# A routed expert layer whose tile loop is split into two phases, with two tables of tiles

## The diff under test

The first 48 tiles (`SURE`) are taken from a first table that counts only full tiles of groups 0 to 6. The last group's eight row scatters are issued one after every third tile scatter, the second table gives the other 24 tiles. The hit matrices are built in the first eight steps of the tile loop and summed after it. Two squares for each group are put into the attention loop of ScalarE, and VectorE's `route_normalize` (it writes `xr`) moves behind `probs_T(g, 2)` (it copies PT) and the keys.

```diff
+SURE = 2 * (B - GB) * S // 128 - E0
@@ sync
+            sp.wait_ge(Z["sent0"], 16 * B)
+            sp.wait_ge(Z["sent1"], 16 * (B - 2 * GB))
+            sp.wait_ge(Z["tab_step"], SURE_KNOWN)
+            for n in range(RING):
+                load(n, n)
+            load_ring(0)
             ...
             for reg in tail_regs:
                 row = sp.snap(reg, min_val=0, max_val=E0 * CAP - 128)
                 sp.dma_start(sent_rows[ds(row, 128), :], zeros[:]).then_inc(Z["tail_done"], 16)
+            with sp.Fori(RING, SURE - RING, RING) as i:
+                load_ring(i)
             sp.wait_ge(Z["tail_done"], 16 * E0)
-            sp.wait_ge(Z["sent0"], 16 * B)
-            sp.wait_ge(Z["sent1"], 16 * B)
+            sp.wait_ge(Z["sent7"], 16 * 2 * GB)
             sp.wait_ge(Z["tab_done"], 1)
-            for n in range(RING):
-                load(n, n)
-            with sp.Fori(0, TILES - RING, RING) as i:
+            with sp.Fori(SURE - RING, TILES - RING, RING) as i:
+                load_ring(i)
             ...
+            sp.wait_ge(Z["cnt_ps"], 1)
@@ tensor
+            pe.wait_ge(Z["ahead_step"], GB * (NG - 1))
+            mm(pb[5][:, 0, 0:E0], ones_b[:], ahead[:, 0, :], start=True, stop=True).then_inc(Z["cnt_a"], 1)
             routed_T(NG - 1); gates(NG - 1)
             ...
-            for g in range(NG):
-                pe.wait_ge(Z["hit_done"], g + 1)
-                for b in range(g * GB, g * GB + GB):
-                    last = mm(pb[7][:, 0, b:b + 1], hits[:, b * S:(b + 1) * S], ones_b[:, 0:1], start=True, stop=True)
-            last.then_inc(Z["cnt_ps"], 1)
-            pe.wait_ge(Z["tab_done"], 1)
+            pe.wait_ge(Z["tab_step"], SURE_KNOWN)
             ...
-            with pe.Fori(RING, TILES - RING - BODY + 1, BODY) as i:
+            with pe.Fori(RING, SURE - 2 * BODY, BODY) as i:
+                tiles(i)
+            pe.wait_ge(Z["tab_done"], 1)
+            with pe.Fori(SURE - 2 * BODY + RING, TILES - RING - BODY + 1, BODY) as i:
+                tiles(i)
             ...
+            pe.wait_ge(Z["hit_done"], NG)
+            for b in range(B):
+                last = mm(pb[5][:, 0, b:b + 1], hits[:, b * S:(b + 1) * S], ones_b[:, 0:1], start=True, stop=True)
+            last.then_inc(Z["cnt_ps"], 1)
@@ scalar, attention(g, ...)
                 if q is not None:
                     stage(q, 1 - half)
+                    square(2 * q); square(2 * q + 1)
@@ gpsimd
+            def send_part(n, half, signal):
+                pool.indirect_dma_start(sent_rows, ...).then_inc(Z[signal], 16)
-            for p in range(NG - 3, NG):
+            for p in range(NG - 3, NG - 1):
                 send(p, p % 2)
+            mark(NG - 1, 1)
             for i in range(TILES):
                 scatter(i, i % BODY)
+                if i % 3 == 1 and i < 3 * 2 * GB:
+                    send_part(i // 3, 1, "sent7")
@@ vector, attention(g, ...)
                 if q is not None:
                     newton(q, 3)
+                probs_T(g, 2)
+                if following:
+                    keys(g + 1); keys_rest(g + 1)
+                if q is not None:
                     route_normalize(q)
-                if following:
-                    keys(g + 1)
-                probs_T(g, 2)
-                if following:
-                    keys_rest(g + 1)
@@ vector, after the groups
+            def spread_table(n_tiles, to, weights, n): ...   # five steps over n_tiles x 7
+            def tiles_in(compare, add, n): ...               # three steps, one of 8 x 32
+            def sure_table():                                # 13 steps, for 48 tiles
+                dve.wait_ge(Z["cnt_a"], 1)
+                ...
             route_normalize(q)
+            sure_table()
             gates(q)
             ...
-            # 15 steps and one more for 72 tiles
+            # 21 steps and one more for the other 24 tiles, with what the first 48 used taken off
             ...
-            for g in range(NG):
+            def hit(g):
                 tt(hits[...], iota[...], ends[...], ALU.is_equal).then_inc(Z["hit_done"], 1)
-            dve.wait_ge(Z["cnt_ps"], 1)
-            ts(bound[:], pb[7][:, 0, 0:B], 1.0, None, ALU.min).then_inc(Z["bound_done"], 1)
             ...
             for at in range(BODY):
                 tile_step(at, at)
+                hit(at)
             ...
+            dve.wait_ge(Z["cnt_ps"], 1)
+            ts(bound[:], pb[5][:, 0, 0:B], 1.0, None, ALU.min).then_inc(Z["bound_done"], 1)
```

More of the change, by code:

```diff
@@ L128, in build @@
         counts, tails = sb("counts", [128, E0]), sb("tails", [128, E0])
+        taken, used = sb("taken", [128, E0]), sb("used", [128, E0])
         tail_rows = sb("tail_rows", [128, E0], I32)
@@ L190, in build @@
             st_r ra_done ve_r_done ln_r_done r_r_done nt_r rstd_r_done xr_done xrT_ps xrT_sb gate_ps gate_sb stage_done
-            both_done dif_done pos_ps place_done mine_done slotf_done slot_done sent0 sent1 ahead_step
-            cnt_all tab_step tab_done tail_done zeros_done xtT_ps xtT_sb h_ps sig_done g_pre g_done w_now y_ps yt_done
+            both_done dif_done pos_ps place_done mine_done slotf_done slot_done sent0 sent1 sent7 ahead_step
+            cnt_a cnt_all tab_step tab_done tail_done zeros_done xtT_ps xtT_sb h_ps sig_done g_pre g_done w_now y_ps yt_done
             odds_done halves_step held row_marks token_rows_done trash_done bk_done row_to_done ye_in0 ye_in1 y_acc y_acc2
@@ L204, in build @@
         done_rows = nc.dram_tensor("done_rows", (SPARE + 2 * B * S, D), F32).ap()
+        SURE_KNOWN, TAILS_KNOWN = 13, 16
         block = stack.enter_context(nc.Block())
@@ L244, in _, with load, load_ring @@
                 load_ctx(g + 1, 1); load_mask(g + 1)
+            def load(i, at):
+                row = sp.value_load(tile_row[0:1, ds(i, 1)], min_val=0, max_val=E0 * CAP - 128)
+                sp.dma_start(xt[:, at, :], sent_rows[ds(row, 128), :]).then_inc(Z[f"xt_in{at}"], 16)
+            def load_ring(i):
+                for at in range(RING):
+                    sp.wait_ge(Z["xtT_ps"], i + at + 1)
+                    sp.wait_ge(Z["row_to_done"], i + at + 1)
+                    load(i + at + RING, at)
+            sp.wait_ge(Z["sent0"], 16 * B)
[4 more added lines that the diff above has]
+            load_ring(0)
             tail_regs = [sp.alloc_register(f"tail_row{e}") for e in range(E0)]
             sp.wait_ge(Z["trash_done"], 2)
-            sp.wait_ge(Z["tab_step"], 3)
+            sp.wait_ge(Z["tab_step"], TAILS_KNOWN)
             sp.load(tail_regs, tail_rows[0:1, 0:E0])
@@ L252, in _ @@
                 sp.dma_start(sent_rows[ds(row, 128), :], zeros[:]).then_inc(Z["tail_done"], 16)
+            with sp.Fori(RING, SURE - RING, RING) as i:
+                load_ring(i)
             sp.wait_ge(Z["tail_done"], 16 * E0)
-            sp.wait_ge(Z["sent0"], 16 * B)
-            sp.wait_ge(Z["sent1"], 16 * B)
+            sp.wait_ge(Z["sent7"], 16 * 2 * GB)
             sp.wait_ge(Z["tab_done"], 1)
-            def load(i, at):
-                row = sp.value_load(tile_row[0:1, ds(i, 1)], min_val=0, max_val=E0 * CAP - 128)
-                sp.dma_start(xt[:, at, :], sent_rows[ds(row, 128), :]).then_inc(Z[f"xt_in{at}"], 16)
-            for n in range(RING):
-                load(n, n)
-            with sp.Fori(0, TILES - RING, RING) as i:
[L266 to L269, removed]
+            with sp.Fori(SURE - RING, TILES - RING, RING) as i:
+                load_ring(i)
             for at in range(RING):
                 sp.wait_ge(Z[f"yt_out{at}"], 16 * (TILES // RING))
+            sp.wait_ge(Z["cnt_ps"], 1)
             def fetch(g, half):
@@ L538, in _, with tiles @@
                 tile_step(at, at, e[at + 1])
-            with pe.Fori(RING, TILES - RING - BODY + 1, BODY) as i:
+            def tiles(i):
                 e = experts_of(i - 2, BODY + 4)
@@ L756, in square @@
             def square(n):
+                if n == 0:
+                    act.wait_ge(Z["ctxn_in"], 16)
                 act.wait_ge(Z["sq_done"], n)
@@ L800, in _ @@
                     tokens(g + 2)
-            act.wait_ge(Z["ctxn_in"], 16)
             odds_of(NG - 2); route_norm(NG - 1)
-            for n in range(4):
+            for n in range(14, 20):
                 square(n)
             routed_T(NG - 1)
-            for n in range(4, 10):
+            for n in range(20, 26):
                 square(n)
             odds_of(NG - 1); stage(NG - 1, 1)
-            for n in range(10, B):
+            for n in range(26, B):
                 square(n)
@@ L841, in tile_step @@
                     weights(i + 2, at, e)
-            act.wait_ge(Z["tab_done"], 1)
+            act.wait_ge(Z["tab_step"], SURE_KNOWN)
             act.wait_ge(Z["experts_in"], 16 * 4)
@@ L850, in _, with tiles @@
                 tile_step(at, at, e[at])
-            with act.Fori(BODY, TILES - BODY, BODY) as i:
+            def tiles(i):
```

(73 more changed lines are left out.)

## What the kernel has to compute

```python
x = x + _L0_xattn_ref(ctx, _layernorm(x), mask, mask, ...)   # 8 heads of 16
x = x + _L0_ffn_ref(_layernorm(x), Wg, W1, W2, W3)           # the routed experts
x = x + _L1_xattn_ref(_layernorm(x), ctx, patch_lens, ...)   # depooling
x = x + _L1_ffn_ref(_layernorm(x), choice_w, w1, w2)

# _L0_ffn_ref
gate_out = x @ Wg.T
top_v, top_i = top_k(gate_out, 2)
probs = softmax(top_v)
for e in range(8):
    w_e = sum(probs * (top_i == e))
    h1, h2 = x @ W1[e].T, x @ W2[e].T          # 256 wide
    out += ((h1 * sigmoid(h1) * h2) @ W3[e].T) * w_e
```

## The kernel as it stood

| | |
|---|---|
| median of 3 runs | 602.58 us (599.94 to 603.51) |
| the profiled execution, its own time | 600.47 us |
| its span | 598.6 us |
| its mean granted TensorE clock | 0.877 |

### Profiler output for the unedited kernel

One profiled execution on the slowest core, in us unless ns is written; L12 is line 12 of the kernel. 1 busy time (PEld: TensorE's weight loads), 2 busy tenths in 40 slices (PEclk: granted clock), 3 DMA queues, 4 the chain that ended last, 5 costly groups with the idle time before them and its releaser, 6 DMA issues.

```text
span 598.6 us, 13682 instructions
## 1 busy us (share of the span) xinstructions
PE 459.1 (77%) x3871; PEld 368.3 (62%) x3872; DVE 398.0 (66%) x1376; ACT 330.3 (55%) x1131; POOL 160.2 (27%) x182
## 2 busy tenths in 40 slices
PE   0379998998988952159889999946395928999997
PEld 0135664665665741148878888912194917999996
DVE  3726778868878766827777777858557356556652
ACT  0247987967868654926655666623481314545443
POOL 1000000623514437715555555610150000000000
PEclk9998999988989995559999999965588557999999
DMA  7895101202201001212222222234000000000001
GB/s 223 276 328 177 42 19 54 73 28 74 74 24 36 18 24 50 80 42 76 75 74 76 75 75 71 68 123 149 27 1 2 0 1 1 20 28 25 18 18 36
DMA packets 38919, 40.06 MB, mean 67 GB/s; under 512 B 5728, under 2 KB 31456, under 8 KB 38752
## 3 DMA queue, kind: packets, MB, share of 16 engines
q1 hardware_dynamic: 34528, 30.61, 17.6%
q0 software_dynamic: 4352, 8.99, 4.5%
HBM read 27.98 MB, written 11.61 MB: 66 GB/s over the span
## 4 chain that ended last, share of the span: by engine, by line
PE 44%; DVE 6%; issue 3%; ACT 2%; DMA 2%; POOL 2%; SPq 0%; DVEq 0%; ACTq 0%
PE lower L510 12%; PE upper L517 5%; PE lower L629 5%; PE upper L645 5%; PE upper L654 3%; PE lower L618 3%; PE lower L592 2%; PE lower L563 2%; POOL sent_rows L981 1%; PE lower L310 1%; PE lower L496 1%; PE upper L578 1%; PE upper L577 1%; PE lower L637 1%; DVE pick L1480 1%
## 5 line engine op out<-in xcount | busy, mean ns | idle before, releaser
L711 ACT ACTIVATE P<-lower,nm 128x128 f32<-128x128 f32 x256 | 91.4, 420 | 9.1 <-DVE nm L1130 8.8
L510 PE MATMUL lower<-xtT,P 128*128 128x128 f32 x576 | 79.0, 281 | 11.8 <-DVE gl L1427 11.2
L1000 POOL DMA_INDIRECT done_rows<-yt,row_to x72 | 69.7, 968 | 67.4 <-DVE yt L1435 65.1
L510 PEld LDWEIGHTS lower<-xtT,P 128*128 128x128 f32 x576 | 72.0, 196 | 13.7 <-DVE gl L1427 12.1
L711 ACT ACTIVATION_READ_ACCUMULATOR P<-lower,nm 128x1 f32 x256 | 66.7, 261 | 0.0
L824 ACT ACTIVATE sig<-lower 128x256 f32<-128x256 f32 x72 | 27.7, 384 | 51.6 <-PE lower L510 51.6
L1130 DVE TENSOR_REDUCE nm<-lower 128x8 f32<-128x1024 f32 x32 | 39.1, 1222 | 17.7 <-PE lower L364 17.7
L1425 DVE TENSOR_TENSOR gl<-sig,lower 128x256 f32<-128x256 f32 x72 | 30.3, 421 | 28.7 <-ACT sig L824 22.1
L517 PE MATMUL upper<-W3T,gl 128*128 x288 | 48.0, 290 | 1.3 <-DVE gl L1427 0.7
L959 POOL TENSOR_TENSOR xs<-xs,bo 128x512 f32<-128x512 f32 x8 | 10.2, 1280 | 142.5 <-PE lower L364 120.1
L834 ACT ACTIVATE P<-W12T 128x512 f32 x72 | 45.4, 632 | 0.0
(11 more groups left out here) (256 smaller groups left out, 1106.0 us busy)
## 6 DMA issues: line engine op xcount, KB each, us to landing
xt<-sent_rows SPq DMA_DIRECT2D x72, 65.0 KB, 1.9
ctx<-in_ctx SPq DMA_DIRECT2D x1, 4096.0 KB, 20.5
Kq<-done_rows SPq DMA_DIRECT2D x8, 512.0 KB, 3.9
ctxT<-in_ctxT SPq DMA_DIRECT2D x4, 512.0 KB, 5.8
mask_rows<-in_mask_rows SPq DMA_DIRECT2D x8, 256.0 KB, 2.8
V<-in_ctxT SPq DMA_DIRECT2D x4, 512.0 KB, 3.8
W12T<-in_W12T SPq DMA_DIRECT2D x1, 2048.0 KB, 9.9
out<-xs SPq DMA_DIRECT2D x8, 256.0 KB, 2.3
```

The lines of the kernel that those rows point to most:

```text
L510: last = mm(pb[2 + at % 2][:, c, :], W_now[:, at % 2, c, :], xtT[:, at % 2, :], start=True, stop=True)
L711: last = do(P[:, b % 2, h, :], pb[2 * (b % 2) + h // 4][:, h % 4, :], ACT.Exp, bias=nm[:, b % 2, h:h + 1], accum_out=sums[:, b, h:h + 1])
L1000: pool.indirect_dma_start(done_rows, bass.IndirectOffsetOnAxis(ap=row_to[:, at:at + 1], axis=0), yt[:, at % RING, :], None).then_inc(Z[f"y ...
```

## Forecast, written ahead of the run

One engine's order of work was taken to bind twice: GpSimd's scatters before the experts, VectorE's late PT copy in attention. 602.6 - 12.2 - 8 + 3.5 + 0.5 = 586.4 us; predicted 586 us, range 577 to 595.

## Measured

Change in run time: -3.2%.

| | before | after |
|---|---|---|
| median | 601.8 us (599.94 to 603.51, 4 runs) | 582.23 us (581.72 to 584.09, 4 runs) |
| ratio, with its 95% interval | | 0.9681 (0.9643 to 0.9720) |
| profiled execution, its own time | 600.47 us | 581.72 us |
| its span | 598.6 us | 579.9 us |
| mean granted TensorE clock | 0.877 | 0.894 |

The account below looks back on a forecast made before the run.

Parts of the forecast that it names:

- the first main term: Start of the tile loop: the first 48 tiles need only the rows of groups 0 to 6, so it starts 12.2 us earlier.
- the second: Attention loop: with xr behind PT and the keys, PT is copied sooner; 1.3 us in each of six groups, 8 us.
- The hit matrices cost 3.5 us in the first eight tiles: First eight tiles: 4.90 us of VectorE work in eight pieces, where VectorE is nearly as full as TensorE, adds 3.5 us.
- The late scatters cost 0.5 us among the tile scatters: GpSimd in the tile loop: eight late scatters, about 1.27 us each, go between 24 scatters of expert rows, adding 0.5 us.
- the slow case: Reordering gives nothing, scatters hold back 24 tiles by 0.4 us each, hits cost 4.9 us, tail stores 3 us: about 608 us.
- The counting matmuls at the end hide: End of the tile loop: they hide behind the landing of the last scatter and the reload of its rows.

## Looking back

### Why the prediction was right, and which of its terms were off

The forecast was 586 us, 577 to 595; measured were 582.23 us against 601.8, a ratio of 0.9681 (0.9643 to 0.9720). Direction and the first main term held; the second came out near its size for another reason than the forecast's. The gain of 19.6 us has two causes: TensorE's first expert tiles need seven groups' scattered rows instead of eight (13.1 us in the profile), and VectorE frees TensorE sooner in each attention group (8.8 us, net of what the change puts into ScalarE's loop). About half of what the second cause brings is TensorE's clock, which the forecast did not have: that its size came out right is luck. So is it that two smaller errors in the tile loop nearly cancel: 3.5 us forecast for the hit matrices that did not come, and 2.3 us for the stores of zeros that came and were not in the sum. The stages of the two profiles add up to 18.7 us: -0.2 - 8.8 - 13.1 + 2.6 + 0.1 + 0.6 + 0.1.

- *The tile loop starts 12.2 us earlier, because the first 48 tiles wait for one group's scatters fewer.* Right: 13.1 us. The last scatter on the path went from 255.33 to 233.16 us (8.8 us of that come from the attention loop), and the loop followed it. The transpose at 261.65 us that the forecast took for the first tile's is the second's, which changes nothing in the difference. With the attention order put back the same stretch was 11.9 us shorter than before. The cause is read from the chain of waits; two tables without the shorter wait were not run. With the eight late scatters put in one go ahead of the loop the kernel took 584.1 us, a ratio of 0.9691 against 0.9681: the first tiles no longer wait for them, and they fit into the 11.6 us in which GpSimd was idle.
- *The attention order brings 1.3 us in six groups, 8 us, after what later xr and two squares take.* The net was 8.8 us, but out of two terms that were each mis-sized. The order brings more: made alone in the kernel before, it shortened the groups' stretch by 11.4 us (the kernel took 587.5 us, ratio 0.9773 with 0.9712 to 0.9834); undone in the new kernel it cost 10.8 us (593.0 us). The forecast counted only that PT is copied 1.8 us sooner in each group, of which it let 1.3 us survive; TensorE's wait did fall by 1.7 us, from 2.21 to 0.47. It did not count that the matmuls behind the wait ran at a lower granted clock: a pair took 2.07 us and takes 1.12 without it, the four after it took 1.06 and now take 0.60, and the granted clock of the middle groups rose from 0.91 to 0.96 up to 1.00, its level of 2.4 GHz. A group fell from 23.8 to 21.7 us. One group shows the wait alone, the one between the second and the third update of xs: TensorE waited 2.06 us in it before, but the clock stayed full, and with the order alone changed it gained 1.0 us (22.3 to 21.4), where the next four gained 2.2 to 2.5. By that estimate the clock is 5.4 of the 11.4 us.

  Against that stand the squares, which the forecast thought mostly hidden in ScalarE's idle time: they cost about 2.5 us, as the stretch from the first update of xs to GpSimd's marks for group 5 takes 147.8 and 147.9 us with them, at the full clock, and 145.3 without. Without the clock the whole term would by these estimates have been about 3.5 us (11.4 - 5.4 - 2.5), not 8.

  The Trainium skill, TensorE: Matmul & The Clock Gate, in the section on psum-queue depth-cycling, tells of a kernel in which short idle spells between groups of matmuls make the clock go back and forth between its two levels, with a cost paid between the bursts. This trace agrees that the clock falls and comes back once in each of four groups; the cost that it shows lies in the matmuls behind the wait, 0.95 us in one pair after 2.21 us of waiting.
- *The hit matrices cost 3.5 us in the first eight tiles.* This is the step that failed: at most 0.3 us. From the first to the seventh sigmoid both kernels took 11.5 us, and 11.2 with the matrices moved behind the loop. The forecast took VectorE, nearly as full as TensorE, for binding in those tiles. But the first two of those steps took about 2 us each, with TensorE's granted clock at 0.50 and 0.71, and the matrices went where VectorE waited for the sigmoid: the idle time that the sigmoid ended, before the product that needs it, fell from 22.1 to 19.1 us over the loop. Moved behind the loop they do show: 585.9 us, with the stretch from the last sigmoid to the first result rows at 12.6 us instead of 9.6.
- *The late scatters cost 0.5 us among the tile scatters.* 0.2: from the eighth sigmoid to the last 111.6 us before, 111.8 after.
- *SyncE's stores of zeros* stood in the forecast only as part of the slow case, at 3 us, and not in the sum. They cost 2.3 us in the changed kernel's profile: issued in one run of 4.9 us between tile loads, they let the ring of four buffers run dry, and TensorE waited 1.94 us for the ninth tile. Issued earlier in one run they cost no less (a wait of 2.65 us at the fifth tile, 583.4 us, the eighth sigmoid 16.4 us after the first instead of 15.3); one after every second load they cost nothing (13.0 us, against 12.9 before the change).
- *The counting matmuls at the end hide.* Right: 0.1 us up to the first result rows. Behind it the stretch of the picks became 0.6 us longer, in all kernels with the new end of the loop. No run looked into that.

The forecast gain was 16.2 us (12.2 + 8 - 3.5 - 0.5), that of the profiles is 18.7. The 2.5 us between them are 0.9 from the start of the loop, 0.8 from the attention net, 1.4 from inside the loop (2.6 us where 4.0 were forecast: almost nothing for the hit matrices, and 2.3 for the stores of zeros) and 0.2 from the start of the program, less 0.8 at the end.

The parts do not add up exactly. The order alone took off 14.8 us, everything else without the order 9.3, both together 19.6. Not all of that is interaction: the profile of the order alone began its loop 2.7 us earlier for no reason in the change, and the last attention group took anything from 21.3 to 25.4 us from one profile to another. How much of the remainder is real was not settled.

### What to carry to other kernels

Where TensorE waits about 2 us in every turn of a loop, price the wait together with the matmuls behind it and look at their durations: where they were near double here, removing the wait brought the clock back too (23.8 to 21.5 us a group); where they were not, it brought 1.0 us. When a list is consumed in order, let the first consumers wait only for the producers that they need; where the late ones were issued made no difference here beyond the noise (584.1 and 582.2 us). And an issuing engine that feeds a ring should not be given a long run of other transfers: here one after every second load cost nothing, and eight in a row emptied four buffers.

### What the runs showed of the hardware

The same wait is followed by either clock. TensorE was idle for 1.83 us late in the last attention group, and the next sixteen matmuls took 0.64 us in the changed kernel and 1.08 in the one whose late scatters go first, with the same instructions on TensorE. The group took 21.3 us in one and 25.2 in the other, and so about 4 us of such a profile are not the kernel's doing. The Trainium skill, TensorE: Matmul & The Clock Gate, says in the section on what is actually happening that the point at which the clock changes varies from run to run of one kernel. The two profiles are of two kernels; the four runs of the changed kernel alone had mean granted clocks from 0.885 to 0.897, which agrees.

In the tile loop, too, the length of the wait does not settle it. Behind waits for the ninth tile of 1.94 us (the changed kernel) and 2.15 us (the hit matrices behind the loop) the next eight matmuls of the first product took 1.06 us. Behind 2.07 us (the old attention order) and 3.13 us (the late scatters first), and behind 2.65 us at the fifth tile (the stores of zeros earlier), they took 1.91 to 1.92.

SyncE took about 0.52 us from one store to the next (7 steps in 3.7 us), and 4.9 us for eight of them with the load of their registers, though each moves only 128 rows.
